# Issuing the transfers of the row of maxima from ScalarE instead of SyncE, in a fused attention and mixture-of-experts layer

## The edit

The function `turn`, with its waits and its four transfers, moves from SyncE's program to ScalarE's. There it is called for unit 0 before the first step, and in each step for unit u + 1, between the reciprocal of unit u - 1 (in step 1: the copy of the values) and the queries' copy.

```diff
@@ SyncE
-            def turn(u):
-
-                if u > 0:
-                    sp.wait_ge(s_st, 6 * u)
-                sp.wait_ge(v_t, u + 1)
-                for g in range(4):
-                    sp.dma_start(mrow[0:DH + 1:DH, :].bitcast(F32).rearrange("h (j g p) -> h j g p", g=4, p=32)[:, :, g, :],
-                                 mxT[32 * g:32 * g + 2, :, :]).then_inc(d_m[u % 2], 16)
-
             for u in range(UNITS):
-                turn(u)
                 r = (u + 2) // ROUND
@@ ScalarE
+            def turn(u):
+
+                if u > 0:
+                    act.wait_ge(s_st, 6 * u)
+                act.wait_ge(v_t, u + 1)
+                for g in range(4):
+                    act.dma_start(mrow[0:DH + 1:DH, :].bitcast(F32).rearrange("h (j g p) -> h j g p", g=4, p=32)[:, :, g, :],
+                                  mxT[32 * g:32 * g + 2, :, :]).then_inc(d_m[u % 2], 16)
+
             def step(u, k, prev=True, more=True, far=True):
                 i = k % 2
                 exps(u, i)
                 if u == 1:
                     values(u + 1, (k + 1) % ROUND)
                 elif prev:
                     reciprocal(u - 1)
+                if more:
+                    turn(u + 1)
                 if far:
                     high_queries_of(u + 2, i)
                     high_keys_of(u + 2, i)
...
             high_queries_of(1, 1)
             high_keys_of(1, 1)
+            turn(0)
             for k in range(HEAD):
```

## The computation

```python
xn = layernorm(x)                                   # no scale, no bias
k, v = split((xn @ w_kv_down) @ w_kv_up)            # 16 heads x 64 each
q = xn @ w_q
att = softmax(where(causal, q @ k.T * 64 ** -0.5, -inf))
y = (att @ v) @ w_out
# experts: top-1 of 8, hidden size 32, exact gelu, every expert computed and masked
ffn = sum_e mask_e * (gelu((layernorm(xn) * s_e + b_e) @ W1_e + b1_e) @ W2_e + b2_e)
out = x + y + ffn
```

## Where the time went without the edit

| | |
|---|---|
| median of 3 runs | 366.78 us (364.02 to 367.08) |
| the profiled execution, its own time | 364.89 us |
| its span in the trace | 362.8 us |
| PE busy | 339.2 us (93%) |
| DVE busy | 292.6 us (81%) |
| POOL busy | 218.0 us (60%) |
| ACT busy | 210.0 us (58%) |
| chain that ended last | PE 84%, DVE 4%, ACT 3%, issue 3%, DMA 2%, POOL 2%, SPq 1% |
| `yT<-y_now`, issued by SP | x256, 32.0 KB each, 1.9 us to landing |
| `mrow<-mxT`, issued by SP | x128, 1.0 KB each |
| `yT<-in_L_attn_w_kv_down_dram`, issued by ACT | x1, 64.0 KB, 2.9 us to landing |

### Profiler output for the unedited kernel

One profiled execution on the slowest core, in us unless ns is written; L12 is line 12 of the kernel. 1 busy time (PEld: TensorE's weight loads), 2 busy tenths in 40 slices (PEclk: granted clock), 3 DMA queues, 4 the chain that ended last, 5 costly groups with the idle time before them and its releaser, 6 DMA issues.

```text
span 362.8 us, 10830 instructions
## 1 busy us (share of the span) xinstructions
PE 339.2 (93%) x4104; PEld 275.0 (76%) x4104; DVE 292.6 (81%) x828; ACT 210.0 (58%) x435; POOL 218.0 (60%) x371
## 2 busy tenths in 40 slices
PE   1898898999999999999999999999999999999995
PEld 1494787788778888888788888887788888766784
DVE  5947887788778888888788888877888889498995
ACT  1721665566556666655555556665556565786871
POOL 5010688777666667667666767766667667731441
PEclk9975999999999999999999999999999999999999
DMA  7200001112211111122111111223111111141001
GB/s 252 77 0 2 0 11 38 32 35 86 60 32 39 35 28 39 29 85 60 33 36 34 31 31 32 89 62 90 31 32 31 31 37 34 37 135 28 29 29 58
DMA packets 28998, 17.16 MB, mean 47 GB/s; under 512 B 6890, under 2 KB 27540, under 8 KB 28948
## 3 DMA queue, kind: packets, MB, share of 16 engines
q1 hardware_dynamic: 28804, 16.42, 16.1%
q10 hardware_dynamic: 144, 0.07, 0.1%
HBM read 4.54 MB, written 1.05 MB: 15 GB/s over the span
## 4 chain that ended last, share of the span: by engine, by line
PE 84%; DVE 4%; ACT 3%; issue 3%; DMA 2%; POOL 2%; SPq 1%; DVEq 0%; POOLq 0%
PE st L870 22%; PE st L898 19%; PE by L840 8%; PE st L855 6%; PE bq L846 6%; PE by L881 4%; PE st L1063 2%; PE st L1058 2%; PE st L1057 2%; PE be L904 2%; PE be L905 2%; PE be L881 2%; DMA yT<-in_L_attn_x_dram 1%; DVE yT L607 1%; PE st L827 1%
## 5 line engine op out<-in xcount | busy, mean ns | idle before, releaser
L483 ACT ACTIVATE PR<-st 128x512 f32<-128x512 f32 (+1 forms) x192 | 87.2, 529 | 46.7 <-PE st L870 46.7
L365 POOL TENSOR_SCALAR_AFFINE_SELECT PR<-PR 128x256 f32<-128x256 f32 x128 | 49.1, 407 | 82.0 <-ACT PR L483 82.0
L898 PE MATMUL st<-PR,VS 128*32 128x128 f32 (+1 forms) x1792 | 75.9, 320 | 0.0
L898 PEld LDWEIGHTS st<-PR,VS 128*32 128x32 f32 x1792 | 56.6, 110 | 17.2 <-ACT PR L483 5.8
L369 POOL TENSOR_TENSOR PS<-PR 128x384 f32<-128x384 f32 x64 | 64.7, 1011 | 5.3
L466 ACT ACTIVATE QH<-by 128x512 fp32r<-128x512 f32 x32 | 19.2, 600 | 68.1 <-PE by L840 68.0
L375 POOL TENSOR_TENSOR PS<-PS,PR 128x256 f32<-128x256 f32 x64 | 49.0, 765 | 5.0
L870 PE MATMUL st<-QH,KH 64*128 64x512 f32 (+3 forms) x256 | 46.4, 337 | 0.1
L870 PE MATMUL st<-mrow,minus 64*128 64x512 f32 (+3 forms) x256 | 44.2, 323 | 0.7 <-DMA mrow<-mxT 0.6
L870 PE MATMUL st<-QL,KH 64*128 64x512 f32 (+3 forms) x256 | 44.2, 321 | 0.0
L870 PE MATMUL st<-QH,KL 64*128 64x512 f32 (+3 forms) x256 | 43.9, 320 | 0.0
(11 more groups left out here) (247 smaller groups left out, 814.0 us busy)
## 6 DMA issues: line engine op xcount, KB each, us to landing
yT<-y_now SPq DMA_DIRECT2D x256, 32.0 KB, 1.9
mrow<-mxT SPq DMA_DIRECT2D x128, 1.0 KB
w_qk<-w_later SPq DMA_DIRECT2D x3, 512.0 KB, 3.3
yT<-in_L_attn_x_dram SPq DMA_DIRECT2D x4, 256.0 KB, 3.8
yT<-in_L_attn_w_kv_up_dram SPq DMA_DIRECT2D x4, 256.0 KB, 5.8
w_v<-w_later SPq DMA_DIRECT2D x3, 256.0 KB, 2.6
yT<-in_L_attn_w_q_dram SPq DMA_DIRECT2D x1, 512.0 KB, 6.1
w_later<-in_L_attn_w_out_dram SPq DMA_DIRECT2D x1, 512.0 KB
```

The source lines that it names most:

```text
L365: nc.gpsimd.affine_select(out=blocks, in_=blocks, compare_op=ALU.is_ge, fill=0.0, base=0, pattern=[[0, 2], [1, P]], channel_multiplier=-1) ...
L483: nc.scalar.activation(PR[i][h][:, c0:c0 + w], st[h][bank_n][:, 0:w], ACT.Exp).then_inc(a_e, 1)
L898: last = mm(dst, VS[s][:, j, v0:v0 + 32], moved, start=j == 0, stop=j == 3 - c)
```

## Expected

TensorE was taken to set the pace in the loop over units, losing time before the next unit's first score products. Sum: 366.8 - 3.8 (gain) + 1.5 (slips) = 364.5 us, range 358.5 to 372.

## On the chip

New time over old: 1.012, so slower.

| | before | after |
|---|---|---|
| median | 366.06 us (364.02 to 367.08) | 370.92 us (370.18 to 371.87) |
| ratio | | 1.012, 95% interval 1.0083 to 1.0157 |
| the profiled execution, its own time | 364.89 us | 371.87 us |
| its span | 362.8 us | 369.9 us |
| PE busy | 339.2 us | 343.4 us |

The kernel became slower: by 4.9 us between the medians, by 1.2% in the ratio of the runs.

The account below looks back on a forecast made before the run.

Parts of the forecast that it names:

- slips on ScalarE: ScalarE, before each queries' copy: the four issues mostly fit the idle gap, with some slips, +1.5 us.
- The step that failed: from one unit to all: ScalarE's 2.08 us gap before each queries' copy: 2.25 us of issues, started under the last exponential, end by 182.75, costing nothing.
- The term of the gain: SyncE's queue carries only eight stores per unit, so they land sooner and normalising waits less: 3.8 us returned.
- The rival named in the prediction: ScalarE issues cost 0.65 us, start after the reciprocal; units slip 0.4 us, giving 375 us; slower by over 1%: 0.26.

## Looking back

### Why the prediction was wrong

The prediction was 364.5 us: 3.8 us returned by a SyncE with fewer issues, 1.5 us lost by slips on ScalarE. Measured were 370.92 us against 366.06 us, 4.9 us slower.

**The main cause.** In the first two steps ScalarE has no gap for four transfers. In a later step the projection of the next queries comes after the sums and the weighted values of the unit before, so that ScalarE is free for about 2 us between its reciprocal and the queries' copy. In step 0 there is no unit before, and in step 1 the projections stand ahead of that work: the projection follows the maxima at once and is ready while the 2.21 us of issues are still going on. The copy then started 1.37 us (step 0) and 2.06 us (step 1) after its projection was ready, where it had been 0.03 and 0.04 us, and what ScalarE does behind it slipped as well. TensorE waited 0.58 us in step 0 for the keys, copied behind the queries, and 0.65 us in step 1 for the normalising of unit 0, whose reciprocal stands behind both copies in that step; before, it had no such wait at either place. The row of unit 0 itself, issued before step 0, came late too: TensorE waited 1.00 us for it, where it had waited 0.25 us. With the issues of units 0, 1 and 2 put back on SyncE and the other 29 left on ScalarE, the kernel took 365.45 us against 366.05 us (ratio 0.999, 0.9955 to 1.0026); with only those three on ScalarE it was slower by 1.4% (0.8 to 1.9%). Row by row, by medians with about 1 us of uncertainty each: 1.3 us for unit 0, 2.2 us for unit 1, 1.2 us for unit 2.

**The step that failed: from one unit to all.** Whether the four issues fit into ScalarE's gap was worked out on one unit near 181 us and taken for all 32, with 1.5 us for slips. The change cost 4.9 us instead, as far as the runs show all of it with the rows of the first three units. For the units from 4 on the working was right: in the middle of the loop the issues began under the reciprocal's exponential and ended 0.10 us before the copy, idle time before the copy was 2.08 us in both kernels, and between the queries' copies of units 4 and 31 the changed kernel lost nothing on balance. Six of these 28 copies did start 0.06 to 0.40 us after their projection, behind the issues. For the first units the question was never asked. The old trace had the answer: the queries' copies of units 2 and 3 waited 0.71 us and not at all for their projections (40.17 and 47.42 us), where a later unit waits 2.08 us. A reader who lists the idle time before that copy for every unit sees two that have no room.

**The term of the gain.** It was 3.8 us, and none of it shows: from the queries' copy of unit 4 to that of unit 31 the changed kernel's lag went from 7.22 to 7.06 us, and with only the first three rows on SyncE the time was 0.6 us below that of before, in an interval from 1.6 us below to 1.0 us above. The argument was that the stores of a unit's result start and land sooner once SyncE has fewer issues. But in 24 of the 32 units of the kernel before, the issue of the maxima did not hold up the first store: it was over before the result was ready to be stored, for example behind the last store of the unit before, while those stores were still landing. The kernel before, SyncE and then VectorE:

```profile
254.01 5.17 SPq L280 DMA_DIRECT2D yT<-y_now  x8
259.61 2.24 SPq L269 DMA_DIRECT2D mrow<-mxT  x4
```

```profile
262.32 0.69 DVE L701 SCALAR_TENSOR_TENSOR y_now<-st,scratch 128x512 f32<-128x512 f32 x1 [1.17 <-DMA yT<-y_now]
```

The kernel after, SyncE (here one line for several units) and then VectorE:

```profile
251.61 20.00 SPq L271 DMA_DIRECT2D yT<-y_now  x19
```

```profile
260.12 0.69 DVE L703 SCALAR_TENSOR_TENSOR y_now<-st,scratch 128x512 f32<-128x512 f32 x1 [1.16 <-DMA yT<-y_now]
```

From the first store to the normalising that waits for all eight it took 8.31 us before and 8.51 us after; over all such waits of a kernel the median is 7.78 us before (17 waits) and 7.98 us after (15 waits). In the other eight units the issue of the maxima ended 0.23 to 0.31 us after the normalising and held the first store up for that long. The unit that the prediction was worked out on is one of them, with the normalising over at 183.38 us and the issues, begun at 181.43 us, at 183.68 us:

```profile
182.69 0.69 DVE L701 SCALAR_TENSOR_TENSOR y_now<-st,scratch 128x512 f32<-128x512 f32 x1 [0.62 <-DMA yT<-y_now]
...
183.73 6.07 SPq L280 DMA_DIRECT2D yT<-y_now  x8
```

That makes 2.3 us in eight units, the most that taking the maxima off SyncE could shorten this loop by, and the loop was no shorter for it: normalising still waits 16.2 us for the stores, where it waited 17.8 us. The Trainium skill states on the page "DMA: Bandwidth & Descriptors", section "Issuing engines are not separate DMA queues", that transfers of all issuing engines run on the same 16 DMA engines, and that several issuers save only the issuing time. The trace agrees as far as landing goes: a store took 1.9 us to land in both kernels.

**The rival named in the prediction** (each unit slips by 0.4 us, 375 us) was on the right side for a wrong reason. An issue on ScalarE took 0.53 us against 0.51 us on SyncE, four of them 2.21 us against 2.25 us (the 0.56 us per issue in the prediction includes the pause between two issues); they began under the reciprocal and not behind it, and over the units from 4 on nothing was lost on balance.

**What the order inside ScalarE does.** An issue is a part of ScalarE's own instruction stream: what stands behind it waits for it, whatever that is. In these traces a copy of queries, a copy of values and a reciprocal each started 0.04 to 0.05 us after the last of four issues had ended. With the issues put behind the copies in steps 0 and 1 the queries' copy was 3.4 us earlier and the time still 371.18 us (1.2% above before), and in the trace TensorE then waited 1.39 us for the row of unit 1 and 1.18 us for a normalising whose reciprocal had come after the issues. The Trainium skill's page "Perfetto Trace Analysis", section "DMA Instruction — HWDGE (DVE, Sync)", draws the issuing sequencer as held from the semaphore wait to the end of the issue. The trace agrees: in steps 0 and 1 the copy started 0.04 and 0.05 us after the end of the issues, with its projection ready 1.37 and 2.06 us before that start.

**What stays open.** How the loss divides between the issues and TensorE's half clock was not separated. With only the row of unit 0 issued early from ScalarE, the cost was 1.3 us over all executions and 0.45 us among those with a mean granted clock of 0.977 (four of each kernel); in the profiled one TensorE waited 0.99 us for the row against 0.25 us, and half clock lasted until 40 us against 37 us. Whether the late row makes the half clock last longer, no run shows.

### What to carry to other kernels

Before work is put into an engine's idle gap, list that gap for every round of the loop, the first rounds and the last above all: the steps that fill a pipeline have another order, and the gap of the steady state may not be there. Where there is no gap, an issue costs a computing engine its full length, half a microsecond each here, and moving it elsewhere in the same stream only changes who waits. To shorten a loop of store, landing and reuse, first look whether what is taken from the issuer's queue lay in that loop or in the shadow of the landing.

### What was unexpected in the hardware

The first issue of ScalarE inside the loop was twice as long as the others, wherever it fell. The issues of the row of maxima (length in ns, least/median/most, first and last start), in the changed kernel:

```profile
L490 ACTq DMA_DIRECT2D mrow<-mxT x128: 517/531/1153, 33.6 to 312.4; - x128
```

and with unit 0 alone back on SyncE:

```profile
L501 ACTq DMA_DIRECT2D mrow<-mxT x124: 517/531/1147, 38.5 to 308.9; - x124
```

The first group of four took 2.80 to 3.02 us in every kernel, be it that of unit 0, 1, 2 or 3, and later undisturbed ones 2.21 us. On SyncE the first of these issues took 0.62 to 0.70 us instead of 0.51. What causes it was not tried.

TensorE's granted clock fell to half (1.2 GHz) at 22 to 25 us, during the router's products of 8 columns or just behind them, and came back at 35 to 46 us, in another place in each execution: half for 13.7 us in the profiled execution of before, for 24 us in that of the changed kernel. In the stretch from 36 to 44 us the mean granted clock was 0.94 before and 0.50 after.
